# Attention and recurrence on one core: the product of probabilities and values as one float32 matmul, small vector work in groups

## What was changed

The values are kept as plain float32 (v) and no longer as parts; the exponentials go into the matmul as they are, in one float32 product per step. p_hi, p_lo and v_lo leave, with ScalarE's and VectorE's copies and GpSimd's subtractions that made them. The value product runs one step behind in place of two, and direct exponentials have four buffers in place of three. A kept tile's slot is freed by the value product. VectorE's residual, statistics, normalization and copies of transposes run in groups of a chunk or of four tiles again, at slightly other steps; the queries' parts are made in successive steps in place of every second one; adding positions to the keys is at step 40 in place of 6.

```diff
-PB = 3
-LAG = 2
+PB = 4
+LAG = 1
-AT_ADD_KEYS = 6
+AT_ADD_KEYS = 40
-AT_XHAT = (20, 31, 42, 53, 64)
-XH_HI, XH_LO, X2, XH_T, XH_COPY = 4, 5, 6, 7, 8
+AT_XHAT = (21, 31, 41, 51, 61)
...
-        v_hi = sb("v_hi", [P, NT, D2], F32R)
-        v_lo = sb("v_lo", [P, NT, D2], F32R)
+        v = sb("v", [P, NT, D2])
-        p_hi = sb("p_hi", [P, PB, BANK], F32R)
-        p_lo = sb("p_lo", [P, PB, BANK], F32R)
...
-            def low_part(b, g):
-                ...
-                pool.tensor_tensor(p_lo[:, q, 0:w], probs(g)[:, 0:w], p_hi[:, q, 0:w].bitcast(F32), ALU.subtract)
...
-            def high_part(b, g):
-                ...
-                act.activation(p_hi[:, g % PB, 0:w], probs(g)[:, 0:w], ACT.Copy).then_inc(sem("p_hi_act"), 1)
...
-                pe.wait_ge(sem("p_lo_done"), b * STEPS + g + 1)
+                pe.wait_ge(sem("exp_done"), b * STEPS + g + 1)
...
-                hi, lo = p_hi[:, g % PB, 0:w], p_lo[:, g % PB, 0:w]
-                pe.matmul(ps_v[:, 0:w], v_hi[:, m, :], hi, start=first, stop=False)
-                pe.matmul(ps_v[:, 0:w], v_lo[:, m, :], hi, start=False, stop=False)
-                pe.matmul(ps_v[:, 0:w], v_hi[:, m, :], lo, start=False, stop=last).then_inc(sem("values_done"), 1)
+                pe.matmul(ps_v[:, 0:w], v[:, m, :], probs(g)[:, 0:w], start=first, stop=last).then_inc(
+                    sem("values_done"), 1)
...
-                    if j:
-                        tail(b, j - 1, m)
+                    if j and m == 9:
+                        residual(b, j - 1)
+                    elif j and m == 10:
+                        token_stats(b, j - 1)
+                    elif j and m == 11:
+                        token_moments(b, j - 1)
...
-                    if 0 <= s - AT_XHAT[u] < len(t):
-                        m = t[s - AT_XHAT[u]]
-                        ...
+                    if s == AT_XHAT[u]:
+                        ...
+                        for m in t:
+                            last = dve.tensor_scalar(norm[:, m, :], pre[:, m, :], tok_mv[:, m, 0:1], rstd[:, m:m + 1],
+                                                     ALU.subtract, ALU.mult)
+                        last.then_inc(sem("xhat_done"), 1)
```

More of the change, by code:

```diff
@@ L112 @@
 PROLOGUE = AT_ADD_VALUES[0]
-HIGH_ON_VECTOR = (None, None, None, 4, 2)
 SMALL = 7
@@ L144, in __init__ @@
         self.stored_before = [sum(not self.direct(g) for g in range(j * NT)) for j in range(NC)]
[L145 to L149, removed]
         self.last_use = [max(self.step[t, NC - 1] for t in range(c * CT, min(NT, (c + 1) * CT))) for c in range(NC)]
@@ L173, in __init__ @@
         for tile in sorted((tile for tile in kept if tile[1] < NC - 1), key=lambda tile: self._born[tile]):
-            a, z = self._born[tile], self.step[tile] + 1
+            a, z = self._born[tile], self.step[tile] + 1 + LAG
             for s, spans in enumerate(taken):
@@ L187, in __init__ @@
             ends = [self.step[x] + sh for x in same for sh in (0, -STEPS)]
-            self.freed_by[tile] = max(e for e in ends if e < self._born[tile] + 1)
+            self.freed_by[tile] = max(e for e in ends if e + LAG < self._born[tile] + 1)
         self.prob_freed_by = {}
@@ L202, in direct @@
         return not self.stores(self._tile[g])
-    def high_on_scalar(self, g):
-        every = HIGH_ON_VECTOR[g // NT]
-        return every is None or g % every != 0
     def rows_at(self, b, n, i):
@@ L235, in before_in_bank_1 @@
         events += [(AT_XHAT[u] + 3, "xhT_done", -1, u) for u in range(XU)]
[L236 to L256, removed]
@@ L259 @@
-BANKS = 4
-STEPS = NC * NT
-KEYS = ((4, 5, 6, 7, 0, 8, 1, 9, 2, 10, 3, 11, 12, 13, 14, 15, 16, 17),
[4 rows of a table removed]
-V_ORDER = (1, 0, 2, 3, 4)
-AT_VALUES = (78, 82, 86, STEPS + 1, STEPS + 12)
-AT_ADD_VALUES = (30, 48, 66, 84, STEPS + 11)
-AT_ADD_KEYS = 6
[L272 to L279, removed]
-AT_XHAT = (20, 31, 42, 53, 64)
@@ L281 @@
-XH_HI, XH_LO, X2, XH_T, XH_COPY = 4, 5, 6, 7, 8
[L282 to L375, removed]
-        every = HIGH_ON_VECTOR[g // NT]
-        return every is None or g % every != 0
-    def rows_at(self, b, n, i):
-        if not 0 <= i < STEPS:
-            return []
-        image = b if i < AT_FIRST_ROWS else n
-        return [(image, tile) for tile in self._rows[i]] if image is not None else []
-    def ahead(self, b, n, i, by):
-        return (b, i + by) if i + by < STEPS else (n, i + by - STEPS)
-    def bank_freed_by(self, k):
-        emitted = sorted(self.order, key=self.order.get)
-        if k >= BANKS:
-            x, back = k - BANKS, 0
-        else:
-            x, back = max(y for y in range(STEPS) if y % BANKS == k), 1
-        tile = emitted[x]
-        if self.stores(tile):
-            return "kept", self.kept_rank[tile] - back * self.stored
-        return "exp", self.step[tile] - back * STEPS
-    def before_in_bank_1(self, i, first, tail):
-        events = [(3 + (k + 1) * NT, "hid_done", 0, k) for k in range(-2, NC - 1)]
-        events += [(AT_ROWS[k], "max_rows_done", 0, k) for k in range(1, NC)] + [(AT_ROWS[0] - STEPS, "max_rows_done", 0, 0)]
-        events += [(AT_XHAT[u] + XH_T, "xhT_done", -1, u) for u in range(XU)]
@@ L553, in _ @@
             pool.memset(ones_all[:, :].bitcast(F32), 1.0).then_inc(sem("ones_done"), 1)
-            pool.memset(v_hi[:, :, D:D2].bitcast(F32), 1.0).then_inc(sem("ones_done"), 1)
-            pool.memset(v_lo[:, :, D:D2].bitcast(F32), 0.0).then_inc(sem("ones_done"), 1)
+            pool.memset(v[:, :, D:D2], 1.0).then_inc(sem("ones_done"), 1)
             pool.memset(max_rows[:, :, :].bitcast(F32), 0.0).then_inc(sem("max_rows_zero"), 1)
@@ L572, in add_values @@
                 pool.tensor_tensor(xp[:, t, :], x_raw[:, t, :], pos[:, t, :], ALU.add).then_inc(sem("xp_done"), 1)
-            def low_values(b, c):
-                t = slice(tiles(c)[0], tiles(c)[-1] + 1)
-                pool.wait_ge(sem("v_hi_done"), b * NC + V_ORDER.index(c) + 1)
-                pool.tensor_tensor(v_lo[:, t, 0:D], xp[:, t, :], v_hi[:, t, 0:D].bitcast(F32), ALU.subtract).then_inc(
-                    sem("v_lo_done"), 1)
-            def low_part(b, g):
-                w = width(g // NT)
-                q = g % PB
-                if plan.high_on_scalar(g):
-                    pool.wait_ge(sem("p_hi_act"), b * plan.highs_act + plan.high_rank[g] + 1)
-                else:
-                    pool.wait_ge(sem("p_hi_dve"), b * plan.highs_dve + plan.high_rank[g] + 1)
-                reached(pool, sem("values_done"), b * STEPS + g - PB + 1)
-                pool.tensor_tensor(p_lo[:, q, 0:w], probs(g)[:, 0:w], p_hi[:, q, 0:w].bitcast(F32), ALU.subtract).then_inc(
-                    sem("p_lo_done"), 1)
             def iteration(b, n, i):
                 if b is not None:
-                    low_part(b, i)
                     for c, at in enumerate(AT_ADD_VALUES):
@@ L596, in iteration @@
                             add_values(b, c)
-                    for c, at in zip(V_ORDER, AT_VALUES):
-                        if i == at + 1 - STEPS:
-                            low_values(b, c)
                 if n is not None:
@@ L605, in iteration @@
                             add_values(n, c)
-                    for c, at in zip(V_ORDER, AT_VALUES):
-                        if i == at + 1:
-                            low_values(n, c)
             images(pool, iteration)
@@ L624, in high_queries, with take_values @@
                 act.activation(q_hi[:, o], xT[:, o], ACT.Copy).then_inc(sem("q_hi_done"), 1)
-            def high_values(b, c):
+            def take_values(b, c):
                 t = slice(tiles(c)[0], tiles(c)[-1] + 1)
@@ L629, in high_values @@
                 reached(act, sem("values_done"), (b - 1) * STEPS + plan.last_use[c] + 1)
-                act.activation(v_hi[:, t, 0:D], xp[:, t, :], ACT.Copy).then_inc(sem("v_hi_done"), 1)
+                act.activation(v[:, t, 0:D], xp[:, t, :], ACT.Copy).then_inc(sem("v_done"), 1)
             def rows_of_max(b, j):
@@ L642, in keep @@
                 act.wait_ge(sem("scores_done"), b * STEPS + k + 1)
-                reached(act, sem("p_lo_done"), b * STEPS + plan.freed_by[tile] + 1)
+                reached(act, sem("values_done"), b * STEPS + plan.freed_by[tile] + 1)
                 act.activation(kept(tile)[:, 0:w], ps_s[k % BANKS][:, 0:w], ACT.Copy).then_inc(sem("kept_done"), 1)
@@ L650, in exponentials @@
                     act.wait_ge(sem("less_max_done"), b * plan.directs + r + 1)
-                    reached(act, sem("p_lo_done"), b * STEPS + plan.prob_freed_by[r] + 1)
+                    reached(act, sem("values_done"), b * STEPS + plan.prob_freed_by[r] + 1)
                     src = ps_s[plan.order[plan.tile(g)] % BANKS]
@@ L656, in exponentials @@
                 act.activation(probs(g)[:, 0:w], src[:, 0:w], ACT.Exp).then_inc(sem("exp_done"), 1)
-            def high_part(b, g):
-                w = width(g // NT)
```

(124 more changed lines are left out.)

## What the kernel has to compute

```python
B, H, W, D = (16, 48, 48, 96)
x = x + pos_enc[None]
xf = x.reshape(b, h * w, d)
scores = jnp.einsum('bnd,bmd->bnm', xf, xf)
attn = jax.nn.softmax(scores, axis=-1)
out = jnp.einsum('bnm,bmd->bnd', attn, xf)
out = jax.nn.relu(out @ W1 + b1) @ W2 + b2
out = out.reshape(b, h, w, d) + x
# then normalized over the whole image, and passed to the recurrence
```

## Where the time went without the edit

| | before |
|---|---|
| time, median of 3 runs | 8141.22 us (8136.9 to 8141.87) |
| the profiled execution, its time | 8139.97 us |
| its span | 8138.0 us |
| PE busy | 7038.1 us (86%) |
| DVE busy | 5949.3 us (73%) |
| ACT busy | 4910.5 us (60%) |
| POOL busy | 1937.9 us (24%) |
| granted TensorE clock by slice | 0.9 and more in the first 14 of 40 slices, then 0.5 |

### Its profile

One profiled execution on the slowest core, in us unless ns is written; L12 is line 12 of the kernel. 1 busy time (PEld: TensorE's weight loads), 2 busy tenths in 40 slices (PEclk: granted clock), 3 DMA queues, 4 the chain that ended last, 5 costly groups with the idle time before them and its releaser, 6 DMA issues.

```text
span 8138.0 us, 289284 instructions
## 1 busy us (share of the span) xinstructions
PE 7038.1 (86%) x109762; PEld 5784.8 (71%) x109762; DVE 5949.3 (73%) x19858; ACT 4910.5 (60%) x17252; POOL 1937.9 (24%) x1710
## 2 busy tenths in 40 slices
PE   8888888888888858888888888888999999999998
PEld 5666665556666637777777777777888888888887
DVE  6777777777777746666666666667888888888887
ACT  6777777777677735555555555555555555555555
POOL 6666666666666630000000000000000000000000
PEclk9999999999999965555555555555555555555555
DMA  0111111112111020000000000001121112111111
GB/s 23 19 18 22 18 18 18 18 18 31 18 22 18 9 30 17 17 15 17 17 16 17 15 17 16 17 15 38 54 58 53 58 54 58 53 58 54 57 53 57
DMA packets 481061, 245.17 MB, mean 30 GB/s; under 512 B 317407, under 2 KB 451423, under 8 KB 479169
## 3 DMA queue, kind: packets, MB, share of 16 engines
q1 hardware_dynamic: 480804, 242.66, 12.9%
HBM read 143.48 MB, written 99.09 MB: 30 GB/s over the span
## 4 chain that ended last, share of the span: by engine, by line
PE 40%; DVE 15%; ACT 5%; issue 3%; DMA 0%; ACTq 0%; DVEq 0%
PE ps_rz L1454 9%; PE ps_rz L1458 6%; PE ps_rz L1456 6%; DVE new L1364 5%; DVE h_hi L1366 5%; ACT z L1306 5%; DVE kept L1360 5%; PE ps_n L1454 4%; PE ps_g L1477 4%; PE ps_n L1456 3%; PE ps_n L1458 3%; PE ps_g L1496 2%; PE ps_n L1442 1%; PE ps_n L1443 1%; PE ps_n L1444 1%
## 5 line engine op out<-in xcount | busy, mean ns | idle before, releaser
L1454 PE MATMUL ps_rz<-h_hi,wh_hi 97*128 97x16 f16 x18432 | 1597.2, 177 | 573.3 <-DVE h_hi L1366 500.9
L1454 PEld LDWEIGHTS ps_rz<-h_hi,wh_hi 97*128 97x128 f16 x18432 | 1234.0, 104 | 1098.7 <-DVE h_hi L1366 1091.0
L1356 DVE TENSOR_TENSOR_SCAN ps_n<-r,ps_n 96x128 f32<-96x128 f32 x2304 | 978.1, 425 | 1029.3 <-ACT r L1303 1029.3
L1456 PE MATMUL ps_rz<-h_hi,wh_lo 97*128 97x16 f16 x18432 | 1541.0, 174 | 0.0
L1293 ACT ACTIVATE hist<-state 96x64 f32<-96x64 f32 x2304 | 737.9, 320 | 1060.6 <-DVE state L1368 1060.6
L1456 PEld LDWEIGHTS ps_rz<-h_hi,wh_lo 97*128 97x128 f16 x18432 | 1256.1, 106 | 0.0
L1458 PE MATMUL ps_rz<-h_lo,wh_hi 96*128 96x16 f16 x18432 | 1204.0, 176 | 0.0
L1454 PE MATMUL ps_n<-h_hi,wh_hi 97*128 97x16 f16 x9216 | 1080.5, 188 | 0.0
L1456 PE MATMUL ps_n<-h_hi,wh_lo 97*128 97x16 f16 x9216 | 1080.5, 188 | 0.0
L588 POOL TENSOR_TENSOR p_lo<-kept_full,p_hi 128x512 fp32r<-128x512 f32 x640 | 835.3, 1315 | 414.9 <-ACT p_hi L662 300.1
L1303 ACT ACTIVATE r<-ps_rz 96x64 f32<-96x64 f32 x2304 | 515.0, 224 | 619.5 <-PE ps_rz L1458 619.5
(11 more groups left out here) (167 smaller groups left out, 20619.8 us busy)
## 6 DMA issues: line engine op xcount, KB each, us to landing
state_scratch<-hist SPq DMA_DIRECT2D x288, 192.0 KB, 2.1
xw<-xhat_scratch SPq DMA_DIRECT2D x288, 96.0 KB, 1.9
h_fw<-state_scratch SPq DMA_DIRECT2D x144, 192.0 KB, 2.8
h_rv<-state_scratch SPq DMA_DIRECT2D x144, 192.0 KB, 2.7
xT<-in_xT SPq DMA_DIRECT2D x16, 864.0 KB, 15.3
x_raw<-in_x SPq DMA_DIRECT2D x16, 864.0 KB, 5.5
x_scratch<-norm SPq DMA_DIRECT2D x16, 864.0 KB, 4.6
xhat_scratch<-xhT SPq DMA_DIRECT2D x16, 864.0 KB, 12.5
```

What stands on the lines that cost most here:

```text
L1356: dve.tensor_tensor_scan(out=pairs, data0=r[c][:, :, :].rearrange("d c e -> d (c e)"), data1=pairs, initial=0.0, op0=ALU.mult, op1=ALU.add ...
L1454: pe.matmul(out, wh_hi[:, w, :], h_hi[c][:, cols], start=False, stop=False, skip_group_check=True)
L1456: pe.matmul(out, wh_lo[:, w, :], h_hi[c][:, cols], start=False, stop=False, skip_group_check=True)
```

## Expected

The prediction took TensorE as nearest to its limit in the attention stage, VectorE next. It summed +208 - 116 - 64 = +28 us to about 8,170 us, range 8,000 to 8,310, with 0.52 for slower by over 0.2%.

## On the chip

The edit saved 5.0% of the run time.

The kernel after takes 7,726.8 us (median of 4 runs, 7,724.66 to 7,736.72) against 8,139.2 us for the kernel before: the ratio is 0.9495, 95% interval 0.9479 to 0.9510. It is 412 us faster, 5.1%. The forecast was 28 us slower; the measured time lies outside its range of 8,000 to 8,310 us.

The account below looks back on a forecast made before the run.

Parts of the forecast that it names:

- TensorE's longer product, +208 us: Attention stage: the float32 product holds TensorE 0.85 us against 0.69 us, 13 us more an image, 208 us in all.
- GpSimd's subtraction, -116 us: First value product, attention stage: TensorE's idle time ending with p_lo, 7.3 us an image, counted as saved, 116 us.
- Contention and grouping together, -64 us: TensorE's wait for VectorE before the rows of maxima: grouping lengthens, faster operations shorten; net gain 4 us an image, 64 us.
- The rival that was named: Attention stage: GpSimd silent, VectorE's delays mostly vanish, idle falls another 9 us an image, near 8,025 us; chance of faster 0.36.

## Looking back

### Why the prediction was wrong

The main cause of the 412 us is that GpSimd's subtraction of the probabilities' low part left and gave VectorE its speed back, which is worth 222 to 235 us of them. With the subtraction alone taken from the kernel before (its product with the high part instead) the kernel is 222 us faster; with a subtraction of the same size put back that nobody reads it takes the old time (ratio 1.0005); and put beside the new kernel such an unread subtraction costs 235 us. VectorE's busy time in the attention stage was 2,125 us before, 1,824 us without the subtraction and 2,127 us with the unread one. The rest follows in steps: from the kernel without the subtraction to the float32 product, one step behind, with whole values and without the high part's copy, another 96 us (0.9727 to 0.9609), and with the small work in groups and at its new steps 93 us (0.9609 to 0.9495).

Point by point:

- **TensorE's longer product, +208 us: a step that failed.** The prediction called TensorE nearest to its limit and charged every added microsecond in full. The length was right: predicted 0.85 us, measured 0.87, against 0.69 for three part products. Its effect on the time was not. Three part products in place of the float32 one in the new kernel save only 31 us of the 230 that their length adds up to (0.18 us in each full step, half of it in a half one), although TensorE is busy 97% of that stage. Before, TensorE sat idle 15% of the stage and ran part of it at the lower clock; what the longer product alone would cost there was not measured, but the step to it, taken together with the copy and the earlier product, made the kernel 96 us faster.
- **GpSimd's subtraction, -116 us: the other step that failed.** It was counted as the idle time that the profile puts down to p_lo at the value product. That wait was worth nothing: with the wait taken away and an unread subtraction kept, the time stayed. The price lay in VectorE, 222 to 235 us.
- **Contention and grouping together, -64 us.** The prediction read the slow casts (1,073 ns for 4 numbers a partition) as contention, rightly: they take 194 ns without GpSimd and 1,008 ns with an unread subtraction. But it priced this at part of one wait, 4 us an image, and it took grouping as a cost. TensorE's idle time fell from 26.4 us an image (422 us in the stage) to 4.4 (70 us), by 22.0 where the two terms of 116 and 64 us held 11.3. Grouping with its steps gained 93 us.
- **The clock, left out.** A granted clock of 0.93 before means that 14% of the stage ran at 1.2 GHz; 0.07 x 2,864 us is up to 200 us of full-speed work, an estimate. In the new kernel it is 1.00. This is not a cause beside the others: at 1,058 us of the kernel before TensorE stood idle for 5.03 us while VectorE was full, and the granted clock of the next 10 us was 0.66. But whoever sums idle time alone misses it. The account by readings does not close: 352 us less idle time and up to 200 us from the clock, less some 230 us for the longer products, make 322 of the 414 us, and where the rest lies is open.
- **The price of ScalarE's copy** was not in the sum. An unread copy per step in the new kernel costs 64 us. How the 96 us divide between that copy, the earlier product, the values' parts and the product's form is open; these 64 and the 31 us above were measured in the new kernel and only suggest sizes.
- **The rival that was named**, VectorE's delays vanishing with GpSimd silent, was the mechanism, at 8,025 us; it was sized by idle time alone, another 9 us an image, and so fell short by 298 us.

VectorE and GpSimd in detail, new kernel against the kernel before: beside the subtraction the normalization (323 to 689 ns), the cast (194 to 1,073 ns) and the 4-wide tensor_tensor on two SBUF inputs (164 to 913 ns) took longer. The reductions of kept tiles (680 ns, 677 with the subtraction) and the subtraction of the maximum, with one input in SBUF and one in PSUM (677 and 675 ns), kept their length. The section "Who interferes with whom" of the Trainium skill's page "SBUF — State Buffer" states a rule for this: the two engines share one pair of ports, taken for a whole instruction, and it concerns VectorE's operations with two SBUF inputs or in a two-port mode. The measured lengths agree, down to a 4-wide cast that takes about as long as most of one GpSimd subtraction (1,073 ns beside 1,314).

### What to carry to other kernels

Price work on GpSimd by what it does to VectorE's small SBUF operations, and not only by who waits for its result: look for operations of a few elements that take about a GpSimd instruction (here 1,073 ns beside 1,314). Do not charge a change of one engine's work in full, even where that engine is busy nearly all the time: shorter products on a TensorE that was 97% busy gave 31 us of the 230 that they add up to. A wait that the profile names can be worth nothing when taken away, since the time moves to the next one; a stream of the same work that nobody reads separates the wait from the contention.

### What the runs showed that was not expected

- Taking away the hand-over for which TensorE had waited 59.6 us in 1,500 us moved the time by nothing (ratio 1.0005, interval 0.9995 to 1.0014), where the contention of the same instruction costs 2.8%.
- With the float32 product the granted clock in the new kernel was 1.00, with three shorter part products in its place 0.96, and TensorE's idle time in the stage was 70 against 141 us, so that most of what the longer product costs came back.
- The kernel with small VectorE operations in groups, at slightly other steps, was 1.1% faster than the one with the same operations spread; VectorE's busy time in the stage is nearly the same (1,739 and 1,753 us), TensorE's idle time is not (70 and 132 us).
